# Second layer's bias rows: loaded into the ranks' place at the start of the expert stage, in a two-layer gated attention kernel

## The diff under test

`bqk` and `bias_ffn` become names for the memory of `rank` and `prod`, two tables of the ranking, in place of memory of `w_exp`. SyncE issues their five broadcast loads when `experts_known` is signalled, before the stores of the expert stage, and no longer after those stores behind a wait for the last down products. VectorE's wait for the loads and its scaling of `bias_ffn` stay where they are in its program.

```diff
-        bqk = w3(2 * P).rearrange("p (a o) -> p a o", a=2)
-        bias_ffn = w3(T)
+        bqk = rank.rearrange("p i e -> p (i e)").rearrange("p (a o) -> p a o", a=2)
+        bias_ffn = prod.rearrange("p i k e -> p (i k e)")
...
             sp.wait_ge(s.ids_ready, 1)
             sp.dma_start(ctx_t[:, :], c_rows[0:P, :]).then_inc(s.ctx_loaded, 16)
+            sp.wait_ge(s.experts_known, 1)
+            for h in range(2):
+                for n, name in enumerate(["bq1", "bk1"]):
+                    load(bqk[:, n, h * C:(h + 1) * C], a[name].partition_broadcast(P), s.const3_loaded)
+            load(bias_ffn, a["bias"].partition_broadcast(P), s.const3_loaded)
...
             for u in range(LAST_TILES):
                 store_y(TURNS - 1, u)
-
-            for b in range(2):
-                sp.wait_ge(S_(f"dn_done{b}"), OF_BUFFER[b])
-            for h in range(2):
-                for n, name in enumerate(["bq1", "bk1"]):
-                    load(bqk[:, n, h * C:(h + 1) * C], a[name].partition_broadcast(P), s.const3_loaded)
-            load(bias_ffn, a["bias"].partition_broadcast(P), s.const3_loaded)
```

## The program it belongs to

```python
x = x + jnp.tanh(g_xattn[0]) * _L0_xattn_ref(_layernorm(x), ctx_4096, ...)
x = x + jnp.tanh(g_ffn[0]) * _L0_ffn_ref(_layernorm(x), ...)      # 16 experts, top 2
x = x + jnp.tanh(g_xattn[1]) * _L1_xattn_ref(_layernorm(x), ctx_4096, ctx_4096, ..., bq, ..., bk, ...)
x = x + jnp.tanh(g_ffn[1]) * _L1_ffn_ref(_layernorm(x), qweight, lut4, lut8, bias)
```

## The kernel as it stood

| | |
|---|---|
| time, median of 3 runs | 911.19 us (908.71 to 912.93) |
| time of the profiled execution | 913.75 us |
| span of the profiled execution | 912.0 us |
| busy share of the span: TensorE, VectorE, GpSimd, ScalarE | 86%, 79%, 50%, 31% |
| mean granted TensorE clock | 0.966 of full speed |
| hardware queue of SyncE: bytes, share of 16 DMA engines | 49.88 MB, 15.6% |
| software queue of GpSimd: bytes, share of 16 DMA engines | 20.71 MB, 8.2% |

### Profiler output for the unedited kernel

The page is one execution under the profiler, slowest core; times in us unless marked ns, Lnnn a source line. Parts: engine busy times, 40 slices in busy tenths (PEclk is TensorE's granted clock), DMA queues, the critical chain, the costliest instruction groups (busy, mean ns, idle before and its releaser), DMA issues.

```text
span 912.0 us, 19449 instructions
## 1 busy us (share of the span) xinstructions
PE 784.6 (86%) x7201; PEld 513.1 (56%) x7201; DVE 717.1 (79%) x1062; ACT 282.2 (31%) x501; POOL 456.3 (50%) x490
## 2 busy tenths in 40 slices
PE   4678889898989988898899779999999369999896
PEld 1354566465546645664665466777777345555552
DVE  3778888988898888889888773688882368888874
ACT  2112222222222222222222103444444244444452
POOL 5437545754674476457546504466661434444321
PEclk9789999999999999999999968999999679999999
DMA  7102120211112011001000044555553333332310
GB/s 243 58 14 70 58 69 12 69 57 37 43 57 69 11 69 57 34 11 34 11 11 13 4 155 143 167 163 163 162 162 116 124 91 92 92 103 92 92 47 35
DMA packets 32078, 71.01 MB, mean 78 GB/s; under 512 B 6128, under 2 KB 6256, under 8 KB 31792
## 3 DMA queue, kind: packets, MB, share of 16 engines
q1 hardware_dynamic: 25424, 49.88, 15.6%
q0 software_dynamic: 6320, 20.71, 8.2%
q10 hardware_dynamic: 304, 0.01, 0.0%
HBM read 49.88 MB, written 20.71 MB: 77 GB/s over the span
## 4 chain that ended last, share of the span: by engine, by line
PE 60%; DVE 19%; issue 6%; ACT 5%; POOL 1%; DMA 1%; DVEq 1%; ACTq 0%; POOLq 0%
PE ps L1200 55%; PE ps L1204 5%; DVE w_exp L806 4%; DVE X L1104 3%; DVE stats L767 2%; DVE w_exp L836 2%; DVE X L846 2%; ACT work L615 1%; ACT work L599 1%; ACT w_exp L739 1%; DVE w_exp L1165 1%; DVE w_exp L1155 1%; DVE w_exp L1161 1%; POOL w_exp L425 1%; DMA w_exp<-y_slots,slot_of 1%
## 5 line engine op out<-in xcount | busy, mean ns | idle before, releaser
L1200 PE MATMUL ps<-w_exp,work 128*32 128x256 f32 (+1 forms) x1494 | 202.4, 412 | 35.3 <-DVE w_exp L806 34.8
L1200 PEld LDWEIGHTS ps<-w_exp,work 128*32 128x32 f32 (+1 forms) x1494 | 115.2, 138 | 84.6 <-DVE w_exp L806 48.2
L836 DVE TENSOR_TENSOR w_exp<-ps,work 128x1024 f32<-128x1024 f32 x128 | 150.7, 1219 | 15.2 <-PE ps L1200 11.0
L425 POOL TENSOR_TENSOR w_exp<-w_exp 128x512 f32<-128x512 f32 x96 | 119.9, 1273 | 33.6 <-DVE w_exp L836 31.9
L1200 PE MATMUL ps<-work,w_shared 128*128 128x128 f32 x1024 | 121.8, 281 | 0.0
L1200 PE MATMUL ps<-w_exp,w_att 64*64 64x256 f32 (+1 forms) x1312 | 99.3, 391 | 24.9 <-ACTq L651 12.8
L1200 PEld LDWEIGHTS ps<-work,w_shared 128*128 128x128 f32 x1024 | 119.0, 196 | 0.0
L518 POOL DMA_INDIRECT work<-x_rows,work x47 | 78.8, 1677 | 65.4 <-PE ps L1204 58.9
L1200 PE MATMUL ps<-work 32*128 32x256 f32 (+1 forms) x1152 | 93.0, 393 | 20.6 <-DVE w_exp L836 12.9
L806 DVE SCALAR_TENSOR_TENSOR w_exp<-ps,bias_att,work 128x1024 f32<-128x1024 f32 x80 | 99.0, 1272 | 11.1 <-ACT work L584 6.9
L1200 PEld LDWEIGHTS ps<-work 32*128 32x128 f32 (+1 forms) x1152 | 63.5, 189 | 58.9 <-DVE w_exp L836 40.9
(11 more groups left out here) (151 smaller groups left out, 1141.5 us busy)
## 6 DMA issues: line engine op xcount, KB each, us to landing
y_slots<-work SPq DMA_DIRECT2D x47, 256.0 KB, 2.3
ctx_t<-in_ctx SPq DMA_DIRECT2D x32, 256.0 KB
w_exp<-in_w_gu SPq DMA_DIRECT2D x16, 512.0 KB, 3.7
X<-in_x SPq DMA_DIRECT2D x16, 256.0 KB, 4.2
w_exp<-in_w_dn SPq DMA_DIRECT2D x16, 256.0 KB, 4.4
x_rows<-work SPq DMA_DIRECT2D x16, 256.0 KB, 2.0
out<-w_exp SPq DMA_DIRECT2D x16, 256.0 KB, 2.0
w_shared<-in_w_sgu SPq DMA_DIRECT2D x1, 2048.0 KB, 9.6
```

The lines of the kernel that those rows point to most:

```text
L425: pool.tensor_tensor(z[:, 0:SLOT // 4], z[:, 0:SLOT // 4], z[:, SLOT // 4:SLOT // 2], ALU.add).then_inc(s.pairs_added, 1)
L836: dve.tensor_tensor(half_slot(n).rearrange("p (w c t) -> p c w t", w=GW, c=4), ps[:, bank:bank + 2, :].rearrange("p b (h w t) -> p (b h) w ...
L1200: return pe.matmul(out, lhsT, rhs, start=start, stop=stop, **kw)
```

## On the chip

The kernel needs nearly the same time, 0.39% less.

| | before | changed |
|---|---|---|
| median of 8 runs each, us | 912.52 (907.63 to 913.47) | 908.68 (904.78 to 910.53) |
| ratio, 95% interval | | 0.9961 (0.9942 to 0.9980) |
| span of the profiled execution, us | 912.0 | 905.9 |
| mean granted TensorE clock in it | 0.966 | 0.972 |

The medians are 3.8 us apart; the interval of the ratio is worth 1.8 to 5.3 us. The forecast was 3.4 us.

The account below looks back on a forecast made before the run. The prediction took the bound to be the hand-over through memory from expert stage to second layer, where the slow first gather delays the mix. Starting the second mix 3.4 us earlier gave 911.19 - 3.4 = 907.8 us, range 904.3 to 911.3.

Parts of the forecast that it names:

- removing the wait alone: Before the second layer's first mix: with only the bias load gone, a gather landing at 718.64 would leave the mix there.
- a gather's 3.6 us median to landing: At the hand-over to the second layer: the first gather, 7.32 us before, would land in 3.6 us, at about 714.9.
- The sum: Whole kernel: the second mix starts about 3.4 us earlier, so 911.19 - 3.4 = 907.8 us.
- the loads and the gathers sharing the DMA engines: At the hand-over: five broadcast loads in flight share the engines with the first gather, explaining its 7.32 us against 3.6.
- The rival: First gather keeps its 7.32 us; moved loads delay slot gathers and last expert weights by 3.7 us: about 914.9; no separate chance.
- The layer's chain follows unchanged: Second layer after the second mix: its chain follows the mix's start, about 3.4 us earlier, with no change of its own.

## Looking back

### Why the prediction was right, and where one step was not

**The main cause.** The gain came from the gathers of the expert rows, which no longer run beside five broadcast loads of bias rows. The first gather took about 3.3 us (709.39 - 706.06) where it had taken 7.3 us, and the stretch from its issue to VectorE's second mix (the second addition of gathered rows to the residual), called the seam here, fell from 8.24 to 4.81 us. What had come late was its start: before, its queue's first packet moved 5.1 us after its issue, and until then only SyncE's queue, which carries the loads, moved any; in the changed kernel it moved after 1.6 us. With the same loads issued once more at their old place, unread and waited for by no compute engine, that stretch was 8.24 us again and the kernel took 1.0013 of the time before (0.9998 to 1.0028), against 0.9961 (0.9942 to 0.9980) for the change. So loads in flight are the cause, and they account for all of the gain. One reservation: SyncE's next transfer, a load of 256 KB of context rows, moves with the five, from 1.07 us ahead of the gather in the changed kernel to 0.50 us behind it where they stand at their old place. No run moves it alone. Put beside the gather together with the bias row alone it came with 0.93 us, so by itself it is hardly the bulk of the 3.43 us.

**The wait that looked like the cause was not.** The profile before put VectorE's longest wait at this place, 10.97 us, down to the bias load. The prediction read the line behind it, a mix that waited a further 0.83 us for its gather, and concluded that removing the wait alone would gain nothing. That held: with the loads left in place and only the wait and the scaling moved behind the second tile's mix, the kernel took 1.0017 of the time before (0.9993 to 1.0040), and the first mix still started 7.98 us after the gather's issue. A wait is worth nothing by itself where another that the next step needs ends behind it.

**The size.** The prediction took a gather's 3.6 us median to landing for what the slow first ones would take with the loads gone. The second mix was to start 4.85 us after the first gather's issue (1.25 us to the second gather's issue and 3.6 us to its landing); it started after 4.81 us. The sum was 3.4 us; the seam became 3.43 us shorter, and the medians are 3.8 us apart (1.8 to 5.3 us). That the seam came so close is in part luck: two traces with the same loads in flight, the kernel before and the one with the wait alone moved, differ by 0.67 us in it.

**The step that missed: the loads and the gathers sharing the DMA engines.** If the two had shared the engines' capacity, the engines would have been busy and both queues would have moved. In the trace before, the engines' busy share was 0.13 and 0.23 in the first two stretches of 2 us after the gather's issue, with 32 and 75 GB/s moved, all of it SyncE's; then the gathers went through at almost 400 GB/s. The gathers were not slowed by lack of transfer capacity: their first packet came only when most of the loads' slow packets had moved. In six kernels whose last broadcast was issued between 0.43 us ahead of the first gather and 0.04 us behind it, the first addition, which waits for the gather, started 1.3 to 1.4 us after that broadcast's landing. Nor do the costs of single loads add up: back at the old place alone, the bias row lengthened the seam of the changed kernel by 0.06 us and the four short broadcasts by 1.18 us, all five by 3.43 us. With the bias row alone but started beside the gather it was 0.93 us. With all five and the bias row first it was 7.89 - 4.81 = 3.08 us.

Why no packet of the gathers moves for so long is open. The Trainium skill (DMA: Bandwidth & Descriptors, Queues, rings and completion order) says that a DMA engine takes turns between the queues that have work, one packet at a time. By that rule the gathers' rows would have moved between the loads' as soon as the engines had them to move; that for 5.1 us only SyncE's queue moved, where the gathers' first packet came after 1.6 us in the changed kernel, does not agree with it, unless the engines had no work of the gathers before that, which no run here shows. The same section of the Trainium skill says that the signal of a transfer's completion lands only behind every earlier write of its engine, across queues. That the gather landed behind the last broadcast in all six kernels agrees with it, but the gathers' packets started late too, which it does not explain.

**The rival did not come true: that the first gather is slow by itself and the loads would hold up the expert stage instead.** The first gather took 3.3 us with the loads gone. At their new place the bias row took 6.3 us to landing. Of the gathers of slot rows there, the slowest took 6.6 us, where it had been 4.8 us. The gathers and who waited for them, in the trace of the changed kernel, at 541 to 556 us:

```profile
who waited for it (us, times):
  PEld ps L1202: 0.8, 2
...
DMA to landing us min/median/max: 3.3/3.8/6.6
```

TensorE's weight loads waited 0.8 us in total, and the stage, from the signal of the experts' numbers to the issue of the last store, took 159.51 us against 160.08 us. The gathers fill four row buffers ahead of the products, which would explain why so little of the delay came through; no run here has fewer.

**"The layer's chain follows unchanged" can't be read from one pair of traces.** The second layer took 195.03 us after the second mix where it had taken 192.46 us. In the last 35.03 us of it the granted clock was 0.95, in the last 32.46 us of the kernel before 1.00 (both counted from 160 us behind the second mix; the changed kernel had 186 matmuls left there, the kernel before 170). With the bias row alone put back behind the last stores the second layer took 195.53 us and the seam was 4.87 us; in the six traces with a seam above 5 us it took 191.7 to 192.6 us. So in these traces the two short seams come with a second layer some 3 us longer; whether they cause it is open. Executions of one kernel differ by more than the change, and the clock with them: with the bias row alone put back, three executions of ten took 905.0 to 905.4 us at a mean clock of 0.975 to 0.977, seven 911.4 to 913.5 us at 0.961 to 0.966. The medians of before and changed, 3.8 us apart (1.8 to 5.3 us) where the seam gave 3.43 us, show no sign that anything is given back, but do not rule it out.

### What to carry to other kernels

Where a chain passes through a gather from memory, look at what else was issued in the 2 us around it: transfers that nobody waits for can hold it up, here by 3.4 us, with the DMA engines 0.13 busy in the first 2 us. Count the packets by queue in that stretch, not only the bytes: the bytes alone do not tell whose they are. A long wait in the profile may be worth nothing if another wait ends behind it, here 10.97 us, so read the line after it before counting a gain. Small constant loads belong in a stretch where a buffer hides them, as here at the start of the expert stage, even if memory has to be found for them in a dead table.

### What was not expected of the hardware

Four broadcasts of 32 KB each in pieces of 256 B, 128 KB in all, and a load of 256 KB of context rows issued 0.04 us behind the gather kept a 256 KB gather from landing until 5.06 us after its issue. It took 3.3 us with the load of context rows alone, 1.07 us ahead of it. In the first 2 us behind that gather's issue 25 GB/s moved at a busy share of 0.10; in the next 2 us it was 254 GB/s. The gathers' queue moved its first packet 3.3 us after the issue. Which of the loads it was that held it up is not shown. The windows of that kernel (window, its length, GpSimd busy, granted TensorE clock, busy share of the DMA engines, GB/s):

```profile
711.60:713.60 2.00, 1.70 (x2) 1.00 0.10 25
713.60:715.60 2.00, 1.39 (x3) 1.00 0.71 254
```
